# Where the causal mask is added for the score maxima of the first attention: TensorE mask products or a fused VectorE operation

**Profiler page.** How to read it: one execution, slowest core, us unless ns; L and a number is a source line. 1 busy time by engine, 2 the same in 40 slices (tenths; PEclk the granted TensorE clock), 3 DMA queues, 4 the chain that set the end, 5 groups by cost and what they waited for, 6 DMA issues and landing times. The chain is left out here.

```text
span 2028.6 us, 29697 instructions
## 1 busy us (share of the span) xinstructions
PE 1761.9 (87%) x10299; PEld 1053.1 (52%) x10299; DVE 1013.3 (50%) x2630; ACT 886.9 (44%) x1684; POOL 795.0 (39%) x772
## 2 busy tenths in 40 slices
PE   3799999998846998558999999999955999999995
PEld 1456556655535877423344444443332666666664
DVE  4556666667465544218777777777420122212221
ACT  3367666665622222132777777766731111111110
POOL 4222376665634777522121233111123234433322
PEclk8899999999978999887999999999976999999998
DMA  3535556344226888534323442331132133333314
GB/s 110 173 121 164 154 167 178 113 142 125 77 78 160 171 171 171 82 119 150 96 79 94 127 140 79 113 110 60 45 97 92 26 79 84 83 78 80 82 21 104
DMA packets 210675, 223.00 MB, mean 110 GB/s; under 512 B 39870, under 2 KB 201663, under 8 KB 209863
## 3 DMA queue, kind: packets, MB, share of 16 engines
q1 hardware_dynamic: 176746, 177.54, 29.0%
q0 software_dynamic: 33792, 43.71, 11.9%
HBM read 155.10 MB, written 87.06 MB: 119 GB/s over the span
## 5 line engine op out<-in xcount | busy, mean ns | idle before, releaser
L914 DVE TENSOR_REDUCE nmx<-mxb 128x1 f32<-128x512 f32 (+1 forms) x896 | 522.2, 609 | 253.7 <-PE mxb L685 147.2
L772 ACT ACTIVATE pt<-stb 128x512 f32<-128x512 f32 x832 | 475.0, 598 | 257.2 <-PE stb L705 128.9
L685 PE MATMUL mxb<-kst,qst 96*128 96x512 bf16 (+4 forms) x1024 | 335.3, 350 | 32.6 <-DVE nmx L914 21.5
L702 PE MATMUL stb<-qst,kst 99*128 99x512 bf16 (+4 forms) x1024 | 326.0, 343 | 7.1 <-DMA qst<-m3T 4.4
L718 PE MATMUL ob<-pt,va 128*32 128x512 f32 (+3 forms) x2048 | 219.4, 523 | 2.7 <-ACT pt L772 1.7
L1245 POOL DMA_INDIRECT slots<-number,place x192 | 189.5, 987 | 58.6 <-issue 57.9
L702 PEld LDWEIGHTS stb<-qst,kst 102*128 102x128 bf16 (+1 forms) x1024 | 99.1, 99 | 215.0 <-ACT pt L772 134.3
L1768 POOL DMA_INDIRECT x_after_l<-e_y,e_token x64 | 99.5, 1555 | 271.9 <-DVE e_y L1733 257.2
L1215 POOL TENSOR_TENSOR qk<-qk,parts 128x512 f32<-128x512 f32 x64 | 72.9, 1161 | 336.6 <-ACT qk L807 224.8
L685 PEld LDWEIGHTS mxb<-kst,qst 99*128 99x128 bf16 (+1 forms) x1024 | 101.4, 99 | 146.5 <-DVE nmx L914 73.4
L1531 POOL DMA_INDIRECT x_after_l<-e_y,token x64 | 104.4, 1631 | 46.9 <-DMA x_after_l<-e_y,token 19.8
(11 more groups left out here) (258 smaller groups left out, 2891.3 us busy)
## 6 DMA issues: line engine op xcount, KB each, us to landing
qk_parts<-parts SPq DMA_DIRECT2D x16, 1536.0 KB, 6.5
qst<-qk_parts SPq DMA_DIRECT2D x384, 64.0 KB, 2.3
kst<-qk_parts SPq DMA_DIRECT2D x384, 64.0 KB, 2.2
rows<-rows SPq DMA_DIRECT2D x15, 1060.0 KB
crow<-in_ctx SPq DMA_DIRECT2D x16, 512.0 KB, 3.8
x_after_l<-xres SPq DMA_DIRECT2D x16, 512.0 KB, 3.3
e_gu_nat<-in_L_ffn_gate_up_proj SPq DMA_DIRECT2D x64, 128.0 KB
qst<-in_L_ffn_w SPq DMA_DIRECT2D x8, 1024.0 KB, 7.3
```

The source lines that it names most:

```text
L685: last = pe.matmul(out, qst[par][0:rows_used, h, qt * P:(qt + 1) * P], kst[par][0:rows_used, h, 0:nk], start=True, stop=not causal)
L702: last = pe.matmul(bank[:, to:to + S - q_from(kt)], kst[par][0:ROWS, h, kt * P:(kt + 1) * P], qst[par][0:ROWS, h, q_from(kt):S], start=Tru ...
L772: act.activation(pt[:, slot(b, u), q0:S], stb[no % N_ST][:, q0:S], ACT.Exp, scale=SCALE).then_inc(s["st_free"], 1)
L914: last = dve.tensor_reduce(nmx[:, qt, h:h + 1], got[:, at:at + k_to(qt)], AX.X, ALU.max, negate=True)
```

**Old kernel.**

| | before |
|---|---|
| median of 3 runs | 2030.68 us (2028.8 to 2036.93) |
| profiled execution | 2030.42 us, span 2028.6 us |
| granted TensorE clock, mean | 0.947 |
| TensorE (PE) busy | 1761.9 us, 87% |
| VectorE (DVE) busy | 1013.3 us, 50% |
| ScalarE (ACT) busy | 886.9 us, 44% |
| GpSimd (POOL) busy | 795.0 us, 39% |
| mask products for the maxima (L688) | 512, mean 223 ns each in the record |

**Reference program.**

```python
scores = jnp.einsum('bhqd,bhkd->bhqk', wq, wk) / jnp.sqrt(jnp.asarray(Dh, wq.dtype))
causal = jnp.tril(jnp.ones((S, S), bool))[None, None]
mask_value = jnp.finfo(scores.dtype).min
scores = jnp.where(causal, scores, mask_value)
scores = scores + attention_mask[:, None, None, :]
att = jax.nn.softmax(scores, axis=-1)
out = jnp.einsum('bhqk,bhkd->bhqd', att, wv)
```

**Change tried.** In the first attention the mask product of the maxima goes. VectorE instead reads each tile of scores from PSUM with `tensor_tensor_reduce`, adds a mask row block `hide_max` (now 128x512, bf16, zeros but for the last 128 columns) and writes the sum back in place and its maximum, not negated, to `nmx`; the negation moves to the first step of `shift_part`. There is one such operation per tile of queries, where two tiles of 256 keys had shared one reduction. The second attention keeps its code.

```diff
-    c.hide_max = sb(c, ctx, "hide_max", [P, P], BF16)
+    c.hide_max = sb(c, ctx, "hide_max", [P, S], BF16)
...
-                       base=0, pattern=[[-1, P]], channel_multiplier=1).then_inc(c.tables, 1)
+                       base=S - P, pattern=[[-1, S]], channel_multiplier=1).then_inc(c.tables, 1)
...
-                                     start=True, stop=not causal)
-                    if causal:
-                        last = pe.matmul(out[:, nk - P:nk], c.identb[:, :], c.hide_max[:, :], start=False, stop=True)
+                                     start=True, stop=True)
...
-                (h, qt, _), *others = MAX_BANKS[u]
-                if others and others[0][1] == qt:
-                    last = dve.tensor_reduce(nmx[:, qt, h:h + 2], got[:, 0:2 * k_to(qt)].rearrange("p (h k) -> p h k", h=2),
-                                             AX.X, ALU.max, negate=True)
-                else:
-                    for h, qt, at in MAX_BANKS[u]:
+                for h, qt, at in MAX_BANKS[u]:
+                    if causal:
+                        last = dve.tensor_tensor_reduce(got[:, at:at + k_to(qt)], got[:, at:at + k_to(qt)], c.hide_max[:, S - k_to(qt):S],
+                                                        op0=ALU.add, op1=ALU.max, scale=1.0, scalar=HIDDEN, accum_out=nmx[:, qt, h:h + 1])
+                    else:
                         last = dve.tensor_reduce(nmx[:, qt, h:h + 1], got[:, at:at + k_to(qt)], AX.X, ALU.max, negate=True)
...
-                cast = dve.tensor_copy(m3[hf][:, :, r, :], nmx[:, :, heads])
+                if causal and r == 0:
+                    cast = dve.tensor_scalar(m3[hf][:, :, r, :], nmx[:, :, heads], -1.0, None, ALU.mult)
+                else:
+                    cast = dve.tensor_copy(m3[hf][:, :, r, :], nmx[:, :, heads])
...
-                    dve.tensor_tensor(nmx[:, :, heads], nmx[:, :, heads], m3[hf][:, :, r, :], ALU.subtract).then_inc(link, 1)
+                    if causal and r == 0:
+                        dve.scalar_tensor_tensor(out=nmx[:, :, heads], in0=nmx[:, :, heads], scalar=-1.0, in1=m3[hf][:, :, r, :],
+                                                 op0=ALU.mult, op1=ALU.subtract).then_inc(link, 1)
+                    else:
+                        dve.tensor_tensor(nmx[:, :, heads], nmx[:, :, heads], m3[hf][:, :, r, :], ALU.subtract).then_inc(link, 1)
```

**Estimate beforehand.** The prediction took TensorE to bound the first attention: 2030.7 us, less 25 us for removed mask products, plus 7 us for VectorE holding TensorE up, gives about 2013 us, range 1999 to 2045 us.

**After the run.** New time over old: 0.9957, so close to no change.

The changed kernel takes 2024.84 us (median of 8 runs, 2020.42 to 2027.07) against 2032.56 us for the kernel before (8 runs, 2028.8 to 2036.93). The ratio is 0.9957, interval 0.9943 to 0.9971: 7.7 us faster, less than half a per cent; 17.7 us had been forecast. The span of the profiled execution is 2024.1 us, against 2028.6 us for the kernel before, and its mean granted clock 0.941 against 0.947; the two traces thus differ by 4.5 us, less than the medians.

What follows compares the result with a forecast made beforehand.

Steps and rivals of the forecast that it cites:

- TensorE sets the pace of the first attention: Steady part of the first attention: TensorE busy 331.66 of 350 us, VectorE 239.50, so TensorE was taken to bound it.
- The turn itself: First attention, steady part: 5.75 items counted in the 350 us window, so one item takes about 60.9 us.
- all 64 removed products per item lie on the path: First attention: removed mask products save 28 us over eight items, all on the path; 25 us counted for a looser first turn.
- Their size: TensorE's stream in the first attention: a mask product costs about 0.055 us, 3.5 us per item.
- VectorE would get 7.6 us more work per item: First attention: 1.2 us for splitting eight paired reductions plus 6.4 us for delivering maxima; VectorE at about 49 us per turn.
- The 256-key form: VectorE's operation on 256 elements in the first attention should take about 0.42 us, judged from the 128, 384 and 512 sizes.
- The delivery of the maximum: VectorE's fused operation, first attention: 0.1 us allowed for the maximum beside the full output, 6.4 us for 64 operations.
- VectorE would now and then hold TensorE up: First attention: with only two banks for the maxima, VectorE sometimes delays TensorE; 7 us taken off the gain.
- The rival, VectorE setting the pace: First attention: fused operations some 0.3 us longer, about 65 us per item, 2063 us; slower by over 0.5% given 0.23.
- The granted clock: Steady part of the first attention: read as 1.00 in the profile before; the sum had no term for a fall.

**Why the prediction was right in direction and too high in size.**

The main cause of the small gain: the time that TensorE saved turned into longer waits at fixed handoffs, because 40.0 us of each 62 us turn (the time from one item of the batch to the next) are the length of a string of indirect stores on GpSimd, and behind the longer waits the granted clock fell. With 24 of the 32 stores per item left out on both sides, the same change brings 15.3 us (2029.38 to 2014.13 us) instead of 7.7 us (2032.56 to 2024.84 us). The traces of the two kernels as they are show it too. The first turn, with only 4 stores, fell from 63.36 to 61.07 us; the next three, with 32 stores each, fell by 0.71, 0.64 and 0.30 us; the last three got 5.4 us longer together (146.7 to 152.1 us), with 23.3 us at half clock where there had been 3.4 us.

With the string kept and TensorE given 0.85 us of useless work (a filler) ahead of the longest wait, the changed kernel takes 2016.36 us instead of 2024.84 us. How much of these 8.5 us is the filler's doing stays open: in the traces 3.8 of 7.7 us lie in the last turn, which has no filler and ran at full clock in one trace (37.35 us) and with 9.6 us at half clock in the other (41.15 us). The string makes the longest wait (1.95 us with it, 1.00 us without), and between 160 and 560 us the falls of the clock in the changed kernel come behind waits of 1.3 to 2.1 us, though not behind each: the string and the clock are two parts of one loss, which no run parts cleanly.

- That TensorE sets the pace of the first attention was read from its busy share, 331.66 of 350 us. This is right as an average and failed as a step. GpSimd was busy for 43.34 of 62.45 us of a turn, less than TensorE, but in one string: its rows span 39.96 us before and 39.97 us after. With few stores the same stretch takes 37.43 us before and 35.85 us after. A less busy engine with a string that others wait for sets the length of its stretch. The turn itself had been taken as 60.9 us, from a count over a window that holds the start of a shorter turn; it is 62.45 us.
- That all 64 removed products per item lie on the path failed. Their size was nearly right: 0.055 us each, 3.5 us per item, was forecast, and with few stores and VectorE's work unchanged a steady turn falls from 63.36 to 60.47 us, 2.9 us. The sum over the stage is 19.9 us (2029.38 to 2009.53 us) where 25 us had been counted; in the traces only 1.8 us of it have come by the start of the first turn, when more than two of the eight sets of maxima are done. In the kernel as it is, a full-clock turn with the string falls by 0.7 us only.
- That VectorE would get 7.6 us more work per item was too much: a turn shows 46.54 us after 43.57 us, 3.0 us more. The 256-key form was judged at 0.42 us and takes 0.448 us. The delivery of the maximum, judged at 0.1 us, is an accumulator read of 142 ns that overlaps the operation before or behind it. The Trainium skill, page "VectorE: DVE Perf Modes", section "Two Vector instructions with no wait between them", says that an operation that also writes out its accumulator is two instructions; the trace agrees, with 367 reads beside 368 main operations.
- That VectorE would now and then hold TensorE up, at 7 us in all, came nearest, by luck, in a case that was not forecast: with few stores the fused operation costs 0.6 us per turn and 4.6 us in all. In the kernel as it is the cost hardly shows: with the products simply dropped and VectorE's reductions untouched the kernel takes 2023.67 us, against 2024.84 us.
- The rival, VectorE setting the pace at about 2063 us, did not come near: with the fused operations and the mask products together the kernel takes 2035.11 us.
- The granted clock was taken to stay at 1.00, without a word. It fell: 23.9 us at 1.2 GHz between 160 and 560 us against none before, and 6.8 us with the filler. The Trainium skill, page "TensorE: Matmul & The Clock Gate", section "What's actually happening", says that "the default state is throttled, and activity releases the throttle". This case agrees in kind: with work removed TensorE had 23.9 us at half clock, and with useless work added 6.8 us.

So the forecast of 17.7 us missed in two places. The products were worth 19.9 us and not 25 us even with few stores; less the 4.6 us of VectorE's longer operations (7 us had been allowed), 15.3 us were to be had. Of these, half (7.6 us) went to the string and the clock, for which the sum had no term. This split is taken from medians of different sets of runs; the kernel before moved by 2.4 us between those sets (2032.34 and 2029.95 us).

**What to carry to other kernels.**

Before counting an engine's removed work as gain, follow each wait of that engine back through every engine, the little-used ones too, and compare a stretch between two fixed marks before and after: a string of the same length in both (39.96 and 39.97 us here) is the first suspect, and leaving part of it out tests that. A turn that happens to lack the string, as the first one here, is a free control. Look at the granted clock of the stretch as well as its busy share; if removing work makes TensorE's waits longer, the clock may take back what the removal gave (5.4 us in the last three turns here), and a cheap test is to put useless products into the wait.

**What was not expected of the hardware.**

- TensorE's clock halved in steady work that was over 90% busy: 317.30 of 350 us busy, longest waits about 2 us. Waits near 1 us were not followed by it in the steady turns; of those near 1.95 us most were, not all. With the products dropped and VectorE's reductions untouched, even a wait of 2.22 us once had no fall behind it, and in the kernel before with 24 of the 32 stores per item left out a fall at 519.61 us came behind waits of 1.07 and 1.19 us.
- With 24 of the 32 stores per item left out the kernel before has longer turns (63.36 us instead of 62.45 us). GpSimd's subtraction then falls on VectorE's routing operations, as in this timeline of it:

```profile
283.31 2.31 POOL L1215 TENSOR_TENSOR qk<-qk,parts 128x512 f32<-128x512 f32 x2 [23.59 <-ACT qk L811]
...
283.37 1.15 DVE L1050 TENSOR_SCALAR lo_u<-idx 128x32 uint32<-128x32 uint32 x1
...
284.64 1.03 DVE L1055 TENSOR_TENSOR place<-lo_u,hi_u 128x32 uint32<-128x32 uint32 x1
...
286.33 0.39 PE L685 MATMUL mxb<-kst,qst 99*128 99x512 bf16 x1 [1.14 <-DVE nmx L914]
```

  The first of these VectorE operations has a median of 0.174 us in the profile before; beside GpSimd's subtraction it took 1.15 us, and TensorE then waited 1.14 us for the bank of maxima behind it. The first turn of the kernel before, which has few stores, shows the same (1.15 us at 221.97 us, a wait of 1.14 us behind it); in its turns with the string the operation took 0.17 or 0.18 us. The string had kept the two apart. The Trainium skill, page "SBUF — State Buffer", section "Who interferes with whom", tells of VectorE operations that contend with GpSimd for a shared port; the rows agree with that, and no run here separates it from other causes.
